# A two-layer graph kernel: VectorE's neighbour work split by tiles, and the second layer's edge lists summed in bf16 halves

**Profile.** How to read it: one execution, slowest core, us unless ns; L and a number is a source line. 1 busy time by engine, 2 the same in 40 slices (tenths; PEclk the granted TensorE clock), 3 DMA queues, 4 the chain that set the end, 5 groups by cost and what they waited for, 6 DMA issues and landing times.

```text
span 959.7 us, 12626 instructions
## 1 busy us (share of the span) xinstructions
PE 732.5 (76%) x3586; PEld 464.0 (48%) x3637; DVE 705.5 (74%) x2966; ACT 660.8 (69%) x667; POOL 525.2 (55%) x518
## 2 busy tenths in 40 slices
PE   1586684878786788878796878777777867899997
PEld 0354452555444454545363444444443765466654
DVE  8476684889777777877777867768676974597774
ACT  1686764989787878878797878787777432455542
POOL 4021047374553727373645566575757675777772
PEclk9898776799978878897878878888877767999999
DMA  9999999999999999999999999999992111233232
GB/s 296 421 416 417 423 419 383 394 399 413 411 415 416 413 420 409 412 405 404 406 400 412 380 414 397 409 384 411 393 400 92 34 35 37 62 81 83 72 83 61
DMA packets 55751, 305.53 MB, mean 318 GB/s; under 512 B 13825, under 2 KB 31442, under 8 KB 39296
## 3 DMA queue, kind: packets, MB, share of 16 engines
q1 hardware_dynamic: 27936, 274.74, 70.2%
q0 software_dynamic: 17152, 23.15, 8.4%
q10 hardware_dynamic: 10592, 6.82, 2.4%
HBM read 295.65 MB, written 12.71 MB: 321 GB/s over the span
## 4 chain that ended last, share of the span: by engine, by line
DMA 46%; PE 23%; ACT 13%; issue 7%; DVE 6%; POOL 4%; ACTq 0%; POOLq 0%; DVEq 0%
DMA adj_in<-in_adj 41%; ACT ind L661 12%; PE ps L920 5%; DMA x<-in_x 3%; PE ps L1130 3%; POOL val L552 2%; PE ps L1132 2%; PE ps L1153 1%; PE ps L1154 1%; PE ps L1148 1%; PE ps L1155 1%; PE ps L1141 1%; PE ps L899 1%; PE ps L1145 1%; DMA wh_table<-whbar 1%
## 5 line engine op out<-in xcount | busy, mean ns | idle before, releaser
L661 ACT ACTIVATE ind<-adj_in 128x4096 bf16<-128x4096 int32 x128 | 462.6, 3614 | 118.5 <-DMA adj_in<-in_adj 111.0
L920 PE MATMUL ps<-ind,bit_w 128*128 128x512 bf16 x1018 | 313.2, 455 | 70.9 <-ACT ind L661 65.3
L552 POOL DMA_INDIRECT val<-in_adj,val_idx x144 | 145.5, 1011 | 197.0 <-DVE val_idx L1576 146.9
L534 POOL DMA_INDIRECT rows_in<-wh_table,idx x180 | 197.5, 1097 | 62.8 <-issue 62.8
L920 PEld LDWEIGHTS ps<-ind,bit_w 128*128 128x128 bf16 x1024 | 112.9, 113 | 232.7 <-ACT ind L661 83.5
L1380 DVE MAX8 cand<-ps 128x8 f32<-128x256 f32 x256 | 91.1, 419 | 42.4 <-PE ps L920 42.1
L612 POOL DMA_INDIRECT adj_in<-g_table,idx x96 | 99.1, 1032 | 34.6 <-issue 28.6
L575 POOL DMA_DIRECT2D wh_table<-rows_in x16 | 12.2, 761 | 100.0 <-DVE rows_in L1334 100.0
L917 PE MATMUL ps<-idx_r,idx_w 128*128 128x512 bf16 x86 | 41.4, 482 | 21.9 <-ACT ind L661 21.9
L1691 DVE TENSOR_SCALAR adj_in<-iota,edge_row,val 128x128 f32<-128x128 f32 x128 | 34.7, 357 | 13.4 <-PE ps L1132 12.3
L965 PE MATMUL ps<-rows_in,ident 128*128 128x132 f32 x120 | 27.9, 319 | 19.4 <-DVE rows_in L1490 19.2
(11 more groups left out here) (293 smaller groups left out, 1555.3 us busy)
## 6 DMA issues: line engine op xcount, KB each, us to landing
adj_in<-in_adj SPq DMA_DIRECT2D x128, 2048.0 KB, 18.2
wh_table<-rows_in POOLq DMA_DIRECT2D x16, 264.0 KB, 8.4
g_table<-t_buf ACTq DMA_DIRECT2D x16, 256.0 KB, 25.5
out<-rows_in SPq DMA_DIRECT2D x16, 256.0 KB, 2.4
rows_in<-wh_table,idx POOLq DMA_INDIRECT x180, 6.6
val<-in_adj,val_idx POOLq DMA_INDIRECT x144
adj_in<-g_table,idx POOLq DMA_INDIRECT x112, 2.6
ind<-g_table,idx POOLq DMA_INDIRECT x16, 6.5
```

What stands on the lines that cost most here:

```text
L534: nc.gpsimd.indirect_dma_start(out=rows_in[:, s % 2, t, k, :], out_offset=None, in_=wh_table, in_offset=bass.IndirectOffsetOnAxis(ap=idx[: ...
L552: nc.gpsimd.indirect_dma_start(out=val2[:, s, k:k + 1], out_offset=None, in_=adj_values, in_offset=bass.IndirectOffsetOnAxis(ap=val_idx2[: ...
L661: nc.scalar.activation(ind[:, (tile * 2 + half) % IND, :], adj_in[:, slot, 0:b - a].bitcast(I32), ACT.Relu, bias=1.0, scale=-1.0, accum_ou ...
L920: ins = nc.tensor.matmul(o, bit_w[:, b, :], ind[:, (tile * 2 + half) % IND, c0:c0 + HALF], start=False, stop=(b == BITS - 1))
```

**Timings so far.**

| what | before |
|---|---|
| median of 3 runs | 973.63 us |
| the profiled execution | 961.52 us |
| its span | 959.7 us |
| busy: PE, DVE, ACT, POOL | 732.5, 705.5, 660.8, 525.2 us |
| chain that ended last | DMA 46%, PE 23%, ACT 13%, issue 7%, DVE 6%, POOL 4% |
| matmuls of `send_lists2` (L1010, L1012), all 16 groups | 35.8 and 35.4 us busy, 288 and 306 ns each |
| `after_off` (L1553) | 37.7 us busy, 32 of 1220 ns |

**Computes.**

```python
N, DIM = 8192, 128
h = relu(layernorm(x))
wh = (h @ weight).reshape(N, 4, 32)
e = leaky_relu(logit_parent[:, None, :] + logit_child[None, :, :], 0.2)
att = softmax(where(adj[..., None] > 0, e, -9e15), axis=1)
x = x + einsum('njh,jhf->nhf', att, wh)        # layer 1: graph attention
h = relu(layernorm(x))
agg = adj @ h
msg = relu(agg @ W_msg.T + b_msg)
x = x + gru_cell(msg, h)                       # layer 2: GRU over summed messages
```

**Change tried.**

`decode` and the search for the 16 largest (now `largest`) work on a range of tiles: three tiles of a group are done in the step in which they are found, after `search(s, 2)`, and only the fourth after `search(s, 3)`. `steps2`, which makes `after_off`, is taken out of `differences2` and stands before `row_maximum`; `differences2` moves behind the three early tiles. Some groups of four instructions become one, and the running sum of `spill` takes two steps for four. `after_off` holds only 0 and 1 and becomes bf16. The whole-number differences are each split into a bf16 value and a bf16 remainder, side by side, so that a matmul of `send_lists2` has 42 bf16 columns where it had 21 f32 columns; `edges2` adds the halves back. The result lies in PSUM bank 7 in place of bank 5, with new waits for it: `message_columns` also waits for `list2_read`.

```diff
+        list_arena = sb("list_arena", [P, 2 * 2 * G * P])
+        after_off = list_arena[:, 0:2 * G * P].bitcast(BF16).rearrange("p (h k r) -> p h k r", h=2, k=2 * G)
+        split = list_arena[:, 2 * G * P:2 * G * P + 2 * G * C2].bitcast(BF16).rearrange("p (a g x c) -> p a g x c", a=2, g=G, x=2)
+        dsend_b, dover_b = split[:, 0], split[:, 1]
+        list2 = list_arena[:, 3 * G * P:3 * G * P + E2 * C2].rearrange("p (e c) -> p e c", e=E2)
...
-            return ps[:, 1 if s >= NG - 2 else 5, R0:R0 + E2 * C2].rearrange("p (e c) -> p e c", e=E2)
+            return ps[:, 1 if s >= NG - 2 else 7, 0:E2 * 2 * C2].rearrange("p (e x c) -> p e x c", e=E2, x=2)
...
+                    if s < NG - 3:
+                        pe.wait_ge(list2_read, s + 2)
...
                     if s == 0:
-                        pe.wait_ge(hbar_done, 2)
-                    elif s < NG - 2:
-                        pe.wait_ge(var2_done, s)
+                        pe.wait_ge(hT_done, NG)
+                    elif 2 <= s < NG - 2:
+                        pe.wait_ge(g_copied, s - 1)
                     for h in range(2):
                         for t in range(G):
-                            nc.tensor.matmul(ps_list2(s)[:, h * 5 + t, :], after_off[:, h, t, :], dsend[:, t, :], start=True, stop=True)
+                            nc.tensor.matmul(ps_list2(s)[:, h * 5 + t], after_off[:, h, t, :], dsend_b[:, t], start=True, stop=True)
                     for n in range(2 * G):
-                        ins = nc.tensor.matmul(ps_list2(s)[:, G, :], after_off[:, n // G, G + n % G, :],
-                                               dsend_over[:, n % G, :] if n else dsend[:, 0, :], start=(n == 0), stop=(n == 2 * G - 1))
+                        ins = nc.tensor.matmul(ps_list2(s)[:, G], after_off[:, n // G, G + n % G, :],
+                                               dover_b[:, n % G] if n else dsend_b[:, 0], start=(n == 0), stop=(n == 2 * G - 1))
                     ins.then_inc(list2_mm, 1)
...
-                def decode(s):
-                    dve.wait_ge(seg_done, s * G + G)
...
+                def decode(s, t0, t1):
+                    g = slice(t0, t1)
+                    dve.wait_ge(seg_done, s * G + t1)
+                    link(V.tensor_scalar(cand_i[:, g], cand[:, g], 0.0, None, ALU.max))
+                    V.tensor_scalar(word_i[:, g], cand_i[:, g], (1 << IBITS) - 1, None, ALU.bitwise_and)
...
+                def largest(t0, t1):
+                    for t in range(t0, t1):
                         ins = V.max(nbr[:, t, 0:8], taken[:, t, :])
                     link(ins)
-                    for t in range(G):
+                    for t in range(t0, t1):
                         ins = V.match_replace(out=taken2[:, t, :], in_to_replace=nbr[:, t, 0:8], in_values=taken[:, t, :], imm_value=0.0)
                     link(ins)
-                    for t in range(G):
+                    for t in range(t0, t1):
                         ins = V.max(nbr[:, t, 8:16], taken2[:, t, :])
                     link(ins)
+
+                def neighbours_early(s):
+                    decode(s, 0, G - 1)
+                    largest(0, G - 1)
+
...
-                        V.tensor_scalar(below[:, t, :], iota[:], send[:, t, KR:KR + 1], None, ALU.is_lt)
+                    V.tensor_tensor(below, iota[:].unsqueeze(1).to_broadcast([P, G, P]),
+                                    send[:, :, KR].unsqueeze(2).to_broadcast([P, G, P]), ALU.is_lt)
...
-                        ins = V.tensor_scalar(ownT[:, par, t, :], iota1[:, 0:P], recv[:, t, K - 1:K], None, ALU.is_equal)
-                    link(ins)
+                    link(V.tensor_tensor(ownT[:, par], iota1[:, 0:P].unsqueeze(1).to_broadcast([P, G, P]),
+                                         recv[:, :, K - 1].unsqueeze(2).to_broadcast([P, G, P]), ALU.is_equal))
...
-                    for n in range(G):
-                        V.tensor_tensor(base2[:, 0, n + 1:n + 2], base2[:, 0, n:n + 1], spill[:, 0, n:n + 1], ALU.add)
-                        link(V.tensor_tensor(base_early[:, n + 1:n + 2], base_early[:, n:n + 1], spill[:, 1, n:n + 1], ALU.add))
+                    link(V.tensor_tensor(spill2[:, :, 2:], spill[:, :, 2:], spill[:, :, 1:G + 1], ALU.add))
+                    V.scalar_tensor_tensor(out=base2[:, 0, 1:], in0=spill2[:, 0, 2:], scalar=-float(P), in1=spill2[:, 0, 0:G],
+                                           op0=ALU.add, op1=ALU.add)
+                    link(V.scalar_tensor_tensor(out=base_early[:, 1:], in0=spill2[:, 1, 2:], scalar=-float(P), in1=spill2[:, 1, 0:G],
+                                                op0=ALU.add, op1=ALU.add))
...
+                def steps2(s):
+                    if s >= 1:
+                        dve.wait_ge(list2_mm, s)
+                    for h in range(2):
+                        V.tensor_tensor(after_off[:, h], iota[:].unsqueeze(1).to_broadcast([P, 2 * G, P]),
+                                              off2[:, h].rearrange("p k g -> p (k g)").unsqueeze(2).to_broadcast([P, 2 * G, P]), ALU.is_ge)
 
                 def differences2(s):
                     dve.wait_ge(shift_mm, s + 1)
-                    if s >= 1:
-                        dve.wait_ge(list2_mm, s)
                     link(V.tensor_tensor(dsend[:], send2[:], ps_shift(s).rearrange("p (g c) -> p g c", g=G), ALU.subtract))
                     wrapped = ps_wrap(s).rearrange("p (g c) -> p g c", g=G)
                     V.tensor_tensor(dsend_over[:, 1:G, :], dsend[:, 1:G, :], wrapped[:, 0:G - 1, :], ALU.subtract)
                     V.tensor_tensor(dsend_over[:, 0, :], dsend[:, 0, :], wrapped[:, G - 1, :], ALU.subtract)
-                    for h in range(2):
-                        ins = V.tensor_tensor(after_off[:, h], iota[:].unsqueeze(1).to_broadcast([P, 2 * G, P]),
-                                              off2[:, h].rearrange("p k g -> p (k g)").unsqueeze(2).to_broadcast([P, 2 * G, P]), ALU.is_ge)
-                    ins.then_inc(after_done, 1)
+                    link(V.tensor_copy(dsend_b[:, :, 0, :], dsend[:]))
+                    link(V.tensor_copy(dover_b[:, :, 0, :], dsend_over[:]))
+                    V.tensor_tensor(dsend_b[:, :, 1, :], dsend[:], dsend_b[:, :, 0, :], ALU.subtract)
+                    V.tensor_tensor(dover_b[:, :, 1, :], dsend_over[:], dover_b[:, :, 0, :], ALU.subtract).then_inc(after_done, 1)
 
                 def edges2(s):
                     dve.wait_ge(list2_mm, s + 1)
-                    V.tensor_scalar(place2[:, :, 0:G], ps_main2(s), -1.0, pid[:, 0:1], ALU.mult, ALU.add)
-                    link(V.tensor_scalar(place2[:, :, G], ps_list2(s)[:, G, K + 2:K + 4], -1.0, pid[:, 0:1], ALU.mult, ALU.add))
+                    link(V.tensor_reduce(list2[:], ps_list2(s).rearrange("p e x c -> p e c x"), AX.X, ALU.add))
+                    V.tensor_scalar(place2[:, :, 0:G], main2, -1.0, pid[:, 0:1], ALU.mult, ALU.add).then_inc(list2_read, 1)
...
-                        decode(s - 1)
+                        decode(s - 1, G - 1, G)
+                        largest(G - 1, G)
...
                         offsets2(s - 1)
+                        steps2(s - 1)
                     if "b" in do:
                         row_maximum(s - 2, par)
+                    if "c" in do:
+                        search(s, 2)
+                        neighbours_early(s)
                     if "t" in do:
                         differences2(s - 1)
-                    if "c" in do:
-                        search(s, 2)
...
-                decode(NG - 1)
+                decode(NG - 1, G - 1, G)
+                largest(G - 1, G)
...
                 offsets2(NG - 1)
+                steps2(NG - 1)
                 child_logits(NG - 1, (NG - 1) % 2)
                 differences2(NG - 1)
```

More of the change, by code:

```diff
@@ L129, in gat_gru_kernel @@
         expo = scr[:, 3 * P:4 * P].bitcast(I32).rearrange("p (g c) -> p g c", g=G)
+        cand_i = expo
         taken2 = scr[:, 0:G * LEVELS * CAND].rearrange("p (g c) -> p g c", g=G)
@@ L142, in gat_gru_kernel @@
         total = sb("total", [P, G])
-        spill = sb("spill", [P, 2, G])
+        spill = sb("spill", [P, 2, G + 2])
+        spill2 = sb("spill2", [P, 2, G + 2])
         base2 = sb("base2", [P, 2, G + 1])
@@ L152, in gat_gru_kernel @@
         dsend_over = sb("dsend_over", [P, G, C2])
-        after_off = sb("after_off", [P, 2, 2 * G, P])
+        list_arena = sb("list_arena", [P, 2 * 2 * G * P])
[3 more added lines that the diff above has]
+        list2 = list_arena[:, 3 * G * P:3 * G * P + E2 * C2].rearrange("p (e c) -> p e c", e=E2)
+        main2 = list_arena[:, 3 * G * P + K:3 * G * P + K + 2 * (5 * C2 + 1)].rearrange("p (h y) -> p h y", h=2)[:, :, 0:G * C2] \
+            .rearrange("p h (k c) -> p h k c", k=G)[:, :, :, 0]
         place2 = sb("place2", [P, 2, G + 1])
@@ L229, in gat_gru_kernel @@
         msgT = carve(ownT[:].rearrange("p a g e -> p (a g e)"), 0, 2)
```

(58 more changed lines are left out.)

16 lines of the change are left out of this document (removed).

**Forecast.** The prediction took the scan as bound by DMA, the end by GpSimd's gather queue and the closing stage by PE. From 973.6 us it took 3 us, and perhaps 1 for a smoother scan, giving 969.8 us, between 963 and 975.

**After the run.** The kernel now needs 0.65% more time.

The changed kernel takes 976.07 us (median of 42 runs) where the kernel before takes 970.3 us in the same comparison: ratio 1.0065, interval 1.0043 to 1.0087. It is slower by about 6 us, where 4 us less were forecast. A few executions of either kernel fall in a slower state; medians count them, ratios leave them out. The profiled execution of the changed kernel has a span of 968.9 us, that of the kernel before 959.7 us, so these two lie 9.2 us apart. What the start of the program adds to this scatter is told at the end.

What follows compares the result with a forecast made beforehand.

Steps and rivals of the forecast that it cites:

- Neither engine is the limit there: Scan: DMA always busy, PE and DVE about 74 of 100 us, so its end stays put within 2 us.
- a smoother scan: Scan: steadier running perhaps takes 1 us off the total.
- while DVE waited for the last pack: Last group: three of four tiles done early in this wait, saving about 1 us decoding and 1.8 of 2.6 us searching.
- The gain at the end: After the last tile: DVE's cast frees the gathers 2.8 us sooner, nearly all moving GpSimd's queue and everything behind forward.
- the 3 us in the sum: Whole kernel: the amount taken off 973.6 us, ahead of perhaps 1 us from the scan.
- A lower clock at its start: Closing stage's start: PE, with less to do, might be clocked lower and lose time; no separate chance given.
- the bf16 halves bring nothing by themselves: Scan and end: bf16 matmuls save PE 3 to 4 us per group, but PE is no limit and GpSimd's queue is full.
- The strongest way to the other side: Every group: DVE late for packs or PE waiting for `list2_read`, 0.5 us in 16 groups, about 979 us; slower overall 0.10.
- The two rows that were read for the list matmuls: PE's list matmul time, read as 35.8 + 35.4 us, most of which bf16 would remove.

**Why the prediction was wrong.**

A gain of about 4 us was forecast (969.8 us, from 973.63 in three runs), between 963 and 975 us; measured were 976.07 us against 970.3, a loss of about 6 us. Slower by over 0.5% had been given a chance of 0.10. The main cause of the slowdown is one place near the start. The three early tiles, 5.3 us of VectorE's time, were put in step 1 ahead of the last unit of the node table (the projected features of all nodes) that all gathers of the first layer wait for. The store of that unit came 7.2 us later (130.20 for 122.97 us), the first gathered rows 7.4 us later (161.83 for 154.47 us), and the ring of adjacency tiles stood full meanwhile: the DMA engines were idle for 10.8 us around 160 to 190 us, where the kernel before had 1.5 us. With the old order of VectorE (all four tiles of a group decoded after its last search, the differences ahead of the third) in steps 0 and 1 alone and everything else of the change kept, the kernel took 0.998 (0.9935 to 1.0025) of the time before, for 1.0065 (1.0043 to 1.0087) with the change whole. With the new order in those two steps alone it took 5.3 us more than with it in none.

- "Neither engine is the limit there, so I expect the scan's end to stay where it is, give or take 2 us." This is the step that failed. It was argued from the share of DMA between 600 and 700 us (1.00) and from engines busy three quarters of the time, and that is true from 190 us on. But the scan is one stage only from there. In steps 0 and 1, up to about 131 us, the same VectorE also makes the node table, and the first gather waits for it. The kernel before had already a window with a DMA share of 0.85 at 160 to 170 us, which follows VectorE's wait of 11.09 us for the first rows, and it was not read. The scan's end (the start of its last activation) moved by 10.7 us, for the 2 us that were allowed, and the 1 us that a smoother scan was to bring did not come.

- Doing three tiles early "while DVE waited for the last pack". That was read from the last group, where it holds, and carried over to all steps. In step 1 VectorE had other work due at that moment. A second, smaller part of the loss is of the same kind: in step 2 the early tiles stand between the landing of the rows and the search of the fourth tile (20.4 us between them, 17.4 before). With the old order in steps 0, 1 and 2, DMA idled for 2.5 us, for 6.0 with it in steps 0 and 1 alone; in the measured time this part can't be told apart.

- The gain at the end was right in mechanism and nearly in size: VectorE took 5.71 us from the last decode to the cast that frees the gathers, for 8.24 us, which is 2.5 us where 2.8 were forecast. Decoding gave about 1.0 us of it and the search for the largest about 1.7 us, as forecast. GpSimd's wait fell from 3.55 to 0.85 us, but the rest of its queue took about 0.9 us longer, so 1.5 us of it arrived at the end, half of the 3 us in the sum. Even that is not clear of the scatter: from the last activation of the scan to the end it took 225.9 to 226.3 us in the three profiled executions with the old order at the end, and 223.8 to 226.6 us in the five with the new one. The closing stage took 145.4 us in both kernels, from the first of its gathers to the end. A lower clock at its start had been named as a risk; the granted clock from 725 to 760 us was 0.83 after the change and 0.71 before.

- That the bf16 halves bring nothing by themselves was right. The 16 list matmuls of group 0 run from 127.44 to 131.70 us as f32 and from 135.26 to 135.82 us as bf16, and TensorE lost 53.4 us of busy time in all; with the old order in all steps, where the halves, their place in PSUM and the merged instructions are what is left of the change, the ratio was 0.9977 (0.9934 to 1.0021), no difference that is shown. The Trainium skill, in "TensorE: Matmul & The Clock Gate", section "Weight-path perf modes — Fast Weight Load (FWL) and DoubleRow", says that a load of 128 weights that aren't FP32 is sped up by itself; the trace agrees in direction, with loads of 96 ns for 192 ns.

- The strongest way to the other side was named as VectorE being late for the packs or TensorE standing at a new wait, half a microsecond in each of 16 groups. The kind was right, the place wrong: it was an old wait (for the differences of group 0), and TensorE stood at it for 6.07 us once. VectorE's load in all groups cost nothing that these runs can show: with the old order in steps 0 and 1 alone VectorE was busy for 745.2 us and the kernel took 969.92 us, with the old order in all steps it was busy for 712.0 us and the kernel took 968.34 us, the same within their intervals. For the decode, the Trainium skill ("VectorE: DVE Perf Modes", section "The TRN2 errata — SBUF-src ops pay a fixed extra latency per instruction") tells why splitting costs so much load: an instruction has a fixed part. The trace agrees: the first decode instruction took 0.23 us on 128 elements, 0.21 us on 96, and 0.20 us on 32 at the end of the scan (0.18 us in step 1).

- Moving only the differences ahead in step 1 freed TensorE, but VectorE still came to its copy behind the early tiles, and the kernel took 976.02 us, its last two stores 15.0 us apart where the changed kernel has 17.4 and the kernel before 11.1. Moving the tiles behind the table, with no instruction less, put the stores 10.9 us apart. So it is the place of the tiles that delays the table, and both engines' ways to it had to be cleared of them. The ratio of that kernel, 1.0018 (0.9974 to 1.0062), does not show by itself that time was regained; that the order of steps 0 and 1 costs the time rests on the kernels with the old order in them and in all steps.

- Three numbers of the forecast were off by little, and none of them bears on the direction. 973.6 less 3 less 1 is 969.6, not 969.8 us. Half a microsecond in each of 16 groups is 8 us, which gives 977.8 us from the forecast or 981.6 us from the kernel before, not 979. The two rows that were read for the list matmuls, 35.8 and 35.4 us, leave out a third of 6.9 us.

**What to carry to other kernels.**

An order that is good for the steady state has to be read once more against the first steps, where the same engine still makes something that a long queue of gathers waits for. A share of busy time over a hundred microseconds late in a stage says nothing on its start; look for the one window in which the DMA share is below 1, since a stage bound by transfers has nothing to make it up with: here 9.3 us more of idle DMA near the start went with a scan that ended 10.7 us later. When work is moved forward to fill a wait, check that the wait exists in every step that the loop makes, and if not, give the first steps their own order.

**What the runs showed that was not expected.**

The profiled executions fall into two starts. The last part of the input x reaches VectorE at 35.77 us in the kernel before and at 42.22 us in the run with the old order in all steps, and the first store of the table follows at 44.1 to 45.1 us in five executions and at 50.6 to 52.8 us in three. The two kernels' code is the same up to there but for two small fills, so this is hardly the change; it fits part of the scatter of over 10 us among the runs of one kernel, though no kernel was profiled with both starts. Here is that wait in both (timeline of VectorE, kernel before and then the old order in all steps):

```profile
35.77 3.19 DVE L1303 BATCH_NORM_STATS2 st<-x 128x6 f32<-128x128 f32 x16 [7.43 <-DMA x<-in_x]
```

```profile
42.22 3.18 DVE L1312 BATCH_NORM_STATS2 st<-x 128x6 f32<-128x128 f32 x16 [9.20 <-DMA x<-in_x]
```

Why the transfer is late in some executions stays open, and so does its price. The run with the old order in all steps had the late start. Its DMA engines idled for 3.5 us at 40 to 60 us and for 4.2 us at the gathers, 7.7 us in all for 1.5 us in the kernel before, and its span was 5.5 us longer (965.2 for 959.7 us). So a late start may well cost most of its 6 us, and executions are best compared with others of the same start. The kernel before and the changed kernel both have the early one (first store at 44.15 us), so their 9.2 us do not come from it. The kernels with the new order in steps 0 and 1 alone and with the old order everywhere both have the late one, and there too the new order in two steps goes with 5.6 us more of idle DMA at the gathers (9.8 for 4.2 us) and a span 6.4 us longer (971.6 for 965.2 us).
